# Two projections taken by blocks of channels instead of by output tiles, and six filler matmuls fewer, in an eight-core transformer block

## The chip, the cores and the metric

The kernel runs on the eight cores of one Trainium2 chip. Each core works on one element of the batch, and no core waits for another. The time is the device time of the slowest core, in microseconds (us). Each core has a matmul engine (TensorE, PE in the profile, with its weight loads as PEld), a vector engine (VectorE, DVE), an activation engine (ScalarE, ACT), a general engine (GpSimd, POOL) and a queue engine that only issues transfers (SyncE, SP). They run their own instruction streams and meet in semaphores. A matmul reads on-chip memory and accumulates in banks of 128 x 512 floats; ACT and DVE read these banks and write results back to on-chip memory.

## The reference

For each batch element x is 256 tokens by 256 channels, and a context has 77 tokens:

```
x  = layernorm(x0)
a  = LN(cross_attention(x, ctx) @ co + x) * g + be        16 heads of 16 channels
b  = LN(self_attention(a, a)   @ so + a) * g + be         keys: a @ sk + sk_b
c  = LN(gelu(b @ fi + fi_b)    @ fo + b) * g + be         fi: 256 x 1024, fo: 1024 x 256
x1 = x0 + c;   x1 = x1 + fp8_linear(layernorm(x1))
x2 = x1 + masked_cross_attention(layernorm(x1), ctx) @ lo
out = x2 + top-2-of-8 experts(layernorm(x2))
```

The change touches the second attention's keys (`a @ sk`) and the first two of four 256-column parts of `b @ fi`, those of the first phase. Every sum has 256 channels, which the kernel takes as two blocks of 128 (KC = 2).

## The kernel before, in words

Everything of one element stays on chip. The 256 tokens lie in two tiles of 128 rows, called streams 0 and 1; where a tensor is transposed (channels on the partitions) stream s also stands for output channels s x 128 to s x 128 + 127. Every stream has a ring of three accumulation banks and one further bank, `obank`, in which outputs are summed. The order of all phases is one list written by hand, `SCHEDULE`, which every engine walks through; each takes from it what it has to do. A phase that fills a ring bank is a job: TensorE raises `bank_full`, the reader raises `act_read` or `dve_read`, and the bank is free again for the third job after.

Ahead of both places stands the same chain of a layer normalization. DVE takes the statistics of the two streams (L834, L839), POOL their reciprocal roots (L538), DVE writes the normalized rows `Z` (L862), and TensorE transposes each stream in two 128 x 128 pieces (phase `z_t`, L1223). Then the features are written to `feat`, channels on the partitions, with gain and bias: by ACT for stream 0 (L651) and by DVE for stream 1 (L877), each in two instructions, one for each block k of 128 channels. After normalization 2 a rounded copy `feat_hi` comes first (ACT L644, DVE L871), then `feat`, then DVE takes the difference `feat_lo` (L886), because the feed forward product is split into high and low parts that TensorE runs in a faster format: hi x hi and hi x lo in L1433, lo x hi in L1447.

The keys of the second attention (phase `("k", 1)`, L1225 to L1240) are the first consumers of `feat` there: TensorE waits until both streams are read out of the banks (`features`), which is signalled with the second block, and then makes for each output tile s the products of k = 0 and k = 1, with all 256 tokens on the free side. The queries follow in the same way, then stackings of heads (L1289, L1294). The feed forward product (phase `("ffn1", 0)`, L1421 to L1449) waits for `feat_rounded` of both streams, also signalled with the second block, and makes eight matmuls into stream 0's bank, eight into stream 1's, then the low parts bank by bank. ACT applies GELU (L755), DVE splits the result (L1020, L1022).

Where TensorE would be idle the kernel runs fillers: `keep_up` (L1175) multiplies a constant tile into the bank that is about to be written, as often as the table `KEEP_UP` says, 8 times ahead of the keys and 7 times ahead of the feed forward product. Their results are overwritten. In the profile they are L1177.

Of the kernel before, what the change touches and what calls it, by code (L numbers as in the profile page):

```python
# [19 lines left out]
P = 128  # L20
S, D = 256, 256
# [8 lines left out]
KC = D // P  # L30
# [10 lines left out]
STREAMS = (0, 1)  # L41
# [202 lines left out]
for _ph in SCHEDULE:  # L244
# [3 lines left out]
    for _s in STREAMS:  # L248
        for _e in jobs_of(_ph, _s):
# [4 lines left out]
KEEP_UP = {  # L254
    ('z_t', 0): (24, 0), ('q', 0): (4, 0), ('mx', 0, 0): (0, 1), ('mt', 0, 3): (1, 0),
    ('ot', 0, 1): (0, 0),
    ('ao_t', 0): (1, 0), ('z_t', 1): (13, 0), ('k', 1): (8, 0), 
# [3 lines left out]
    ('ot', 2, 1): (0, 0), ('ao_t', 2): (2, 0), ('z_t', 6): (13, 0), ('router',): (1, 0),  # L261
# [1 line left out]

SIGNALS = ("stored", "bank_full", "dve_read", "act_read", "dve_step", "act_step", "pool_step", "hi_ready",
           "var_ready", "z_ready", "resid_ready", "x_biased", "pv_done", "o_full", "o_read_0", "o_read_1",
           "fp16_ready", "feat_rounded", "feat_split", "gelu_split", "x_copied", "logits_ready", "expl_ready", "weights_ready",
           "stack_ready", "wt_full", "wt_copied", "bias_full", "bias_read", "x_summed")


# [35 lines left out]
def build(nc, x, ctx_in, mask0, mask1, mask1_t, weights, w8_t, cols, rows, router_t, router_b, b_experts,  # L305
          constants, out):
    ex = ExitStack()
    with ex:
# [64 lines left out]
        feat = sb("feat", [P, KC, S])  # L373
# [75 lines left out]
        def weight_parts(name, k, a, b):  # L449

            at = W_COLS[name][0] - SPLIT_FIRST + k * W_COLS[name][1]
            return w_hi[:, at + a:at + b], w_lo[:, at + a:at + b]
# [156 lines left out]
        def _(eng):  # L609
# [6 lines left out]
            for ph in SCHEDULE:  # L616
# [19 lines left out]
                elif name == "z_t":  # L636
# [4 lines left out]
                    if n == 2:  # L641

                        for k in range(KC):
                            ins = a_.activation(feat_hi[:, k, tile(s)], b[:, k * P:(k + 1) * P], ACT.Identity,  # L644
                                                scale=col[:, G_SO + k:G_SO + k + 1], bias=col[:, E_SO + k:E_SO + k + 1])
                            ins.then_inc(c.counted("feat_rounded" if k == KC - 1 else "act_step", s), 1)
                    if n in (1, 2):

                        g_, e_ = (G_CO, E_CO) if n == 1 else (G_SO, E_SO)
                        for k in range(KC):  # L650
                            ins = a_.activation(feat[:, k, tile(s)], b[:, k * P:(k + 1) * P], ACT.Identity,  # L651
                                                scale=col[:, g_ + k:g_ + k + 1], bias=col[:, e_ + k:e_ + k + 1])
                            ins.then_inc(c.counted("act_read" if k == KC - 1 else "act_step", s), 1)
                    else:
                        ins = a_.activation(feat[:, :, tile(s)], b[:, 0:KC * P].rearrange("p (k t) -> p k t", k=KC), ACT.Copy)
                        ins.then_inc(c.counted("act_read", s), 1)
# [148 lines left out]
        def _(eng):  # L805
# [17 lines left out]
            for ph in SCHEDULE:  # L823
# [40 lines left out]
                elif name == "z_t":  # L864
# [4 lines left out]
                    if n == 2:  # L869
                        for k in range(KC):  # L870
                            ins = v.tensor_scalar(feat_hi[:, k, tile(s)], b[:, k * P:(k + 1) * P], col[:, G_SO + k:G_SO + k + 1],  # L871
                                                  col[:, E_SO + k:E_SO + k + 1], ALU.mult, ALU.add)
                            ins.then_inc(c.counted("feat_rounded" if k == KC - 1 else "dve_step", s), 1)
                    if n in (1, 2):
                        g_, e_ = (G_CO, E_CO) if n == 1 else (G_SO, E_SO)
                        for k in range(KC):
                            ins = v.tensor_scalar(feat[:, k, tile(s)], b[:, k * P:(k + 1) * P], col[:, g_ + k:g_ + k + 1],  # L877
                                                  col[:, e_ + k:e_ + k + 1], ALU.mult, ALU.add)
                            ins.then_inc(c.counted("dve_read" if k == KC - 1 else "dve_step", s), 1)
                    else:  # L880
                        ins = v.tensor_copy(feat[:, :, tile(s)], b[:, 0:KC * P].rearrange("p (k t) -> p k t", k=KC))
                        ins.then_inc(c.counted("dve_read", s), 1)
# [265 lines left out]
        def _(eng):  # L1148
# [21 lines left out]
            def fill(ins, s, ph, k=0):  # L1170
                assert filled[s] == JOB_OF[ph] + k
                filled[s] += 1
                ins.then_inc(c.counted("bank_full", s), 1)
# [30 lines left out]
            for ph in SCHEDULE:  # L1204
# [8 lines left out]
                elif name in ("z_t", "z_fp8"):  # L1213
                    n = 4 if name == "z_fp8" else ph[1]
                    for s in STREAMS:
                        b = free(s, ph)
                        keep_up(s, ph, b)
                        if n == 0 and s == 0:
                            eng.wait_ge(const_in, 16)
                        if c.news("z_ready", s, Z_COUNT[n]):  # L1220
                            eng.wait_ge(sems["z_ready"][s], Z_COUNT[n])
                        for k in range(KC):
                            last = tr(b[:, k * P:(k + 1) * P], Z[:, s, k * P:(k + 1) * P], ident)  # L1223
                        fill(last, s, ph)
                elif name in ("q", "k", "qk"):  # L1225
                    for i, at, wide, bias in projected(ph):
                        weights_of(ATT[ph[1]]["w"] + "qk"[i])
# [192 lines left out]
                                last.then_inc(c.counted("o_full", s), 1)  # L1420
                elif name == "ffn1":  # L1421
                    eng.wait_ge(ffn_lo_ready, SPLITS_FI)
                    for s in STREAMS:
                        if c.news("feat_rounded", s, 1):
                            eng.wait_ge(sems["feat_rounded"][s], 1)
                    def rounded_part(s):
                        b = free(s, ph)
                        for m in range(2):
                            f = FB // 2 * s + 2 * ph[1] + m
                            for k in range(KC):  # L1430
                                for i, part in enumerate(weight_parts("fi", k, f * P, (f + 1) * P)):

                                    mm(b[:, m * S:(m + 1) * S], part, feat_hi[:, k, :], start=m == k == i == 0, stop=True, skip_group_check=True)  # L1433
                    if ph[1] == 0:
                        for s in STREAMS:
                            rounded_part(s)
                    for s in STREAMS:
                        b = free(s, ph)
                        if ph[1] == 1:
                            rounded_part(s)  # L1440
                        for t in STREAMS:
                            if c.news("feat_split", t, 1):
                                eng.wait_ge(sems["feat_split"][t], 1)
                        for m in range(2):
                            f = FB // 2 * s + 2 * ph[1] + m
                            for k in range(KC):
                                last = mm(b[:, m * S:(m + 1) * S], weight_parts("fi", k, f * P, (f + 1) * P)[0], feat_lo[:, k, :],  # L1447
                                          start=False, stop=True, skip_group_check=True)
                        fill(last, s, ph)  # L1449
# [137 lines left out]
```

## Time and profile before

| | |
|---|---|
| median of 3 runs | 135.17 us (134.68 to 137.37) |
| profiled execution | 134.59 us |
| span of its slowest core, core 6 | 132.8 us (all cores: 132.0 to 132.8) |
| PE busy / on the chain that ended last | 93% / 54% |
| DVE | 62% / 22% |
| POOL | 38% / 11% |
| ACT | 46% / 4% |
| fillers (L1177) in the whole kernel | 137 records, 24.0 us |

The span runs from the first to the last instruction of a core; the profiled time is 1.8 us longer than the span of the slowest core. The busy share of an engine says how much it does, fillers with it. The chain that ended last is followed back from the last instruction, at each step to what released it, and says what the end waited for.

### The profile page before, as it was taken

Reading aid. Unit: us, or ns where it says so; the run is one execution under the profiler, and the core shown is the slowest. Engines: PE = TensorE matmul, PEld = TensorE weight load, DVE = VectorE, ACT = ScalarE, POOL = GpSimd, SP = SyncE. Lnnn points to the kernel's source line nnn. Section 1 sums busy time; section 2 is a strip of 40 time slices with the busy share of each in tenths; the row PEclk is TensorE's granted clock in tenths of the full one; section 3 lists DMA queues with packets and bytes.
Section 4 is the critical chain, followed back from the end, with each engine's and each line's share of the span. In section 5 each row is a group of like instructions: output and inputs, shape, how many; then the busy total and the mean of one; then the engine's idle time right before and its main releaser. Section 6 shows DMA issues by size and latency. Waiting matters only on the chain.

```text
span 132.8 us, 2620 instructions; the slowest of 8 cores (132.0 to 132.8 us)
## 1 busy us (share of the span) xinstructions
PE 123.2 (93%) x979; PEld 101.6 (76%) x979; DVE 82.4 (62%) x251; ACT 60.7 (46%) x136; POOL 50.6 (38%) x93
## 2 busy tenths in 40 slices
PE   6987999989999999998999998899999998999990
PEld 6877997468897876657899997799776667887680
DVE  2426384356356997373666999753384485679882
ACT  4324518759367179665237706465604651140100
POOL 8600438005999551000570002625012799640000
PEclk9999999999999999999999999999999999999999
DMA  3989999830000008900000000000000000000002
GB/s 101 171 226 355 332 360 291 296 127 0 0 0 0 7 0 299 332 9 0 0 0 5 0 0 0 0 5 0 2 0 0 5 0 0 0 0 0 5 0 79
DMA packets 3920, 9.98 MB, mean 75 GB/s; under 512 B 1247, under 2 KB 2244, under 8 KB 3268
## 3 DMA queue, kind: packets, MB, share of 16 engines
q1 hardware_dynamic: 3764, 9.80, 23.1%
q8 instruction: 8, 0.13, 0.4%
q10 hardware_dynamic: 144, 0.02, 0.1%
q14 instruction: 4, 0.03, 0.1%
HBM read 9.55 MB, written 0.26 MB: 74 GB/s over the span
## 4 chain that ended last, share of the span: by engine, by line
PE 54%; DVE 22%; POOL 11%; ACT 4%; issue 4%; DMA 3%; DVEq 0%; POOLq 0%
POOL w_lo L575 8%; PE ring L1187 7%; PE ring L1177 5%; PE ring L1294 5%; PE ring L1289 4%; PE obank L1198 4%; PE ring L1321 3%; DVE Z L862 3%; DMA X<-in_x 3%; PE obank L1187 3%; PE ring L1363 2%; PE ring L1223 2%; PE obank L1418 2%; PE ring L1355 2%; PE ring L1324 2%
## 5 line engine op out<-in xcount | busy, mean ns | idle before, releaser
L1177 PE MATMUL ring<-busy 128*128 128x256 f32 x137 | 24.0, 322 | 1.8 <-POOL busy L511 1.1
L1177 PEld LDWEIGHTS ring<-busy 128*128 128x128 f32 x137 | 20.2, 214 | 2.7 <-POOL busy L511 1.1
L721 ACT ACTIVATE probs<-ring 77x512 f32<-77x512 f32 (+1 forms) x32 | 17.1, 605 | 6.0 <-PE ring L1363 5.8
L948 DVE TENSOR_REDUCE mxv<-ring 128x2 f32<-128x512 f32 x16 | 9.8, 685 | 2.1 <-PE ring L1324 2.1
L538 POOL TENSOR_TENSOR rstd<-mv,half_neg 128x1 f32<-128x1 f32 x6 | 3.3, 554 | 19.0 <-DVE mv L839 19.0
L667 ACT ACTIVATE q_hi<-ring,col 128x256 fp32r<-128x256 f32 (+1 forms) x12 | 5.1, 424 | 11.7 <-PE ring L1187 11.4
L575 POOL TENSOR_TENSOR w_lo<-w,w_hi 128x512 fp32r<-128x512 f32 x8 | 10.1, 1298 | 0.0
L921 DVE SCALAR_TENSOR_TENSOR q_lo<-ring,col,q_hi 128x256 fp32r<-128x256 f32 (+1 forms) x12 | 4.9, 419 | 7.9 <-ACT q_hi L667 7.7
L540 POOL TENSOR_TENSOR rstd<-mv,half_neg 128x2 f32<-128x2 f32 x4 | 2.8, 701 | 17.3 <-DVE mv L846 17.3
L1289 PE MATMUL ring<-q_hi,sel 128*128 128x256 f32 (+1 forms) x48 | 9.4, 292 | 0.0
L556 POOL CAST mpad<-mxv 128x8 fp32r<-128x8 f32 x12 | 2.4, 202 | 17.8 <-DVE mxv L946 12.5
L1294 PE MATMUL ring<-q_lo,sel 128*128 128x256 f32 (+1 forms) x48 | 9.1, 286 | 0.1
L946 DVE TENSOR_REDUCE mxv<-ring 128x4 f32<-128x308 f32 x16 | 6.6, 471 | 3.6 <-PE ring L1321 3.5
L1198 PE MATMUL obank<-probs,Vx 77*17 77x256 f32 (+1 forms) x128 | 8.3, 382 | 0.2 <-ACT probs L721 0.2
L1187 PE MATMUL ring<-feat,w 128*128 128x256 f32 x32 | 7.6, 386 | 0.2
L600 POOL TENSOR_TENSOR w_lo<-w,w_hi 128x512 fp32r<-128x512 f32 x6 | 7.5, 1281 | 0.0
L1355 PE MATMUL ring<-Qs,Ks 64*77 64x256 f32 (+1 forms) x64 | 7.3, 305 | 0.2 <-DVE mxv L948 0.2
L1289 PEld LDWEIGHTS ring<-q_hi,sel 128*128 128x128 f32 x48 | 7.2, 190 | 0.3
L1294 PEld LDWEIGHTS ring<-q_lo,sel 128*128 128x128 f32 x48 | 7.0, 189 | 0.5 <-DVE q_lo L921 0.5
L1418 PE MATMUL obank<-w,ao 128*128 128x256 f32 x24 | 5.9, 388 | 1.3 <-ACT ao L744 1.3
L1363 PE MATMUL ring<-max_t,sel_max 64*77 64x256 f32 (+1 forms) x64 | 6.6, 283 | 0.4 <-DVE max_t L953 0.2
L1187 PEld LDWEIGHTS ring<-feat,w 128*128 128x128 f32 x32 | 5.8, 190 | 1.3 <-issue 0.5
(215 smaller groups left out, 292.6 us busy)
## 6 DMA issues: line engine op xcount, KB each, us to landing
w<-in_weights SPq DMA_DIRECT2D x4, 1024.0 KB, 12.4
w<-in_weights SPq DMA_DIRECT2D x6, 256.0 KB, 9.2
w<-in_weights SPq DMA_DIRECT2D x2, 768.0 KB, 12.1
row<-in_rows SPq DMA_DIRECT2D x1, 1408.0 KB, 10.8
X<-in_x SPq DMA_DIRECT2D x1, 256.0 KB, 3.6
w_raw<-in_w_t SPq DMA_DIRECT2D x1, 256.0 KB
out<-X SPq DMA_DIRECT2D x2, 128.0 KB, 1.7
ctx_raw<-in_ctx SPq DMA_DIRECT2D x1, 77.0 KB
```

Of the source, the lines that this page charges most:

```text
L575: g.tensor_tensor(w_lo[:, split_cols(i)], w[:, split_cols(i, SPLIT_FIRST)], w_hi[:, split_cols(i)].bitcast(F32), ALU.subtract).then_inc(ex ...
L600: g.tensor_tensor(w_lo[:, split_cols(i)], w[:, split_cols(i, SPLIT_FIRST)], w_hi[:, split_cols(i)].bitcast(F32), ALU.subtract).then_inc(ff ...
L721: a_.activation(probs[s][0:np_, 2 * (gb % 2) + row_half(s, ph[3]), :], b[0:np_, :], ACT.Exp, scale=QSCALE).then_inc(c.counted("act_read", ...
L948: ins = v.tensor_reduce(mxv[:, gr, :, p, ph[2] // 2 % 2], b[:, :].rearrange("p (t k) -> p t k", t=TT), AX.X, ALU.max)
L1177: mm(b[:, 0:2 * P], busy[:, 0:P], busy[:, :], start=True, stop=True)
L1187: last = mm(o, left(k), right(k), start=first and k == 0, stop=end and k == n - 1)
L1198: last = mm(obank[j][32 * g:32 * g + HD + 1, s * S:(s + 1) * S], Vx[a][s][0:np_, t, 4 * j + g, :], src, start=t == 0 and s == 0, stop=t == ...
L1289: mm(b[:, j * wide:(j + 1) * wide], sel[:, 2 * key, hp, :], q_hi[s][:, int(key), 0:wide], start=first and j == 0, stop=True, skip_group_ch ...
L1294: last = mm(b[:, j * wide:(j + 1) * wide], sel[:, 2 * key + 1, hp, :], q_lo[s][:, int(key), 0:wide], start=False, stop=True, skip_group_ch ...
L1355: mm(b[0:np_, h * S:(h + 1) * S], Ks[a][s][rows, 2 * j + h, t * P:t * P + np_], Qs[s][rows, 2 * j + h, :], start=a != 2 and h == 0, stop=T ...
L1363: last = mm(b[0:np_, h * S:(h + 1) * S], sel_max[rows, h, 0:np_], max_t[rows, gr, :], start=False, stop=True, skip_group_check=True)
L1418: last = mm(obank[s][:, 0:D], ao[:, k, tile(s)], W(wo, k, 0, D), start=False, stop=k == KC - 1, skip_group_check=True)
```

## The change

The keys of the second attention get a branch of their own, which takes the blocks of channels outermost: wait for block 0 of both streams, products of block 0 for both output tiles, wait for block 1, products of block 1, and each bank is signalled full after its second product. The feed forward product's first phase does the same for its sixteen rounded matmuls. For the waits, ACT and DVE signal each half: `feat_rounded` counts every half, and a new signal `feat_half` counts the first half of `feat`. The second phase of the feed forward product (`ph[1] == 1`) now also takes the blocks outermost within each stream, without a wait. The fillers ahead of the keys go from 8 to 5, those ahead of the feed forward product from 7 to 4.

```diff
-    ('ao_t', 0): (1, 0), ('z_t', 1): (13, 0), ('k', 1): (8, 0), 
-    ('ot', 1, 1): (1, 0), ('ao_t', 1): (2, 0), ('z_t', 2): (13, 0), ('ffn1', 0): (7, 0),
+    ('ao_t', 0): (1, 0), ('z_t', 1): (13, 0), ('k', 1): (5, 0), 
+    ('ot', 1, 1): (1, 0), ('ao_t', 1): (2, 0), ('z_t', 2): (13, 0), ('ffn1', 0): (4, 0),
...
 (ACT, z_t; DVE's z_t in the same way)
-                            ins.then_inc(c.counted("feat_rounded" if k == KC - 1 else "act_step", s), 1)
+                            ins.then_inc(c.counted("feat_rounded", s), 1)
...
-                            ins.then_inc(c.counted("act_read" if k == KC - 1 else "act_step", s), 1)
+                            ins.then_inc(c.counted("act_read" if k == KC - 1 else "feat_half", s), 1)
...
 (TensorE)
+                elif ph == ("k", 1):
+
+                    weights_of("sk")
+                    for k in range(KC):
+                        for t in STREAMS:
+                            if k == 0:
+                                if c.news("feat_half", t, 1):
+                                    eng.wait_ge(sems["feat_half"][t], 1)
+                            elif c.unread(t, ("z_t", 1)):
+                                eng.wait_ge(*c.reader(t, ("z_t", 1)))
+                        for s in STREAMS:
+                            last = mm(free(s, ph)[:, 0:S], W("sk", k, s * P, (s + 1) * P), feat[:, k, :], start=k == 0, stop=k == KC - 1)
+                            if k == KC - 1:
+                                fill(last, s, ph)
...
                     eng.wait_ge(ffn_lo_ready, SPLITS_FI)
-                    for s in STREAMS:
-                        if c.news("feat_rounded", s, 1):
-                            eng.wait_ge(sems["feat_rounded"][s], 1)
-                    def rounded_part(s):
+                    def rounded_part(s, k):
                         b = free(s, ph)
                         for m in range(2):
                             f = FB // 2 * s + 2 * ph[1] + m
-                            for k in range(KC):
-                                for i, part in enumerate(weight_parts("fi", k, f * P, (f + 1) * P)):
-
-                                    mm(b[:, m * S:(m + 1) * S], part, feat_hi[:, k, :], start=m == k == i == 0, stop=True, skip_group_check=True)
+                            for i, part in enumerate(weight_parts("fi", k, f * P, (f + 1) * P)):
+
+                                mm(b[:, m * S:(m + 1) * S], part, feat_hi[:, k, :], start=m == k == i == 0, stop=True, skip_group_check=True)
                     if ph[1] == 0:
-                        for s in STREAMS:
-                            rounded_part(s)
+                        for k in range(KC):
+                            for t in STREAMS:
+                                if c.news("feat_rounded", t, k + 1):
+                                    eng.wait_ge(sems["feat_rounded"][t], k + 1)
+                            for s in STREAMS:
+                                rounded_part(s, k)
                     for s in STREAMS:
                         b = free(s, ph)
                         if ph[1] == 1:
-                            rounded_part(s)
+                            for k in range(KC):
+                                rounded_part(s, k)
```

## Rows read from the trace of the kernel before

**Rows 1.** The head of the page.
```profile
span 132.8 us, 2620 instructions; the slowest of 8 cores (132.0 to 132.8 us)
```

**Rows 2.** The page: PE busy; DMA share in 40 slices of 3.3 us; chain by engine.
```profile
PE 123.2 (93%) x979; PEld 101.6 (76%) x979; DVE 82.4 (62%) x251; ACT 60.7 (46%) x136; POOL 50.6 (38%) x93
...
DMA  3989999830000008900000000000000000000002
...
PE 54%; DVE 22%; POOL 11%; ACT 4%; issue 4%; DMA 3%; DVEq 0%; POOLq 0%
```

**Rows 3.** Chain in order of time, first place (start us, length us, what).
```profile
34.27 3.66 PE ring L1187 x16
37.93 0.24 PE ring L1289 x2
...
47.62 1.30 DVE mxv L948 x2
```

**Rows 4.** Chain in order of time, second place.
```profile
79.96 0.67 DVE stats L834 x2
```

**Rows 5.** Timeline of the first place (start, length together, engine, line, count, idle before).
```profile
32.83 0.81 ACT L651 ACTIVATE feat<-ring,col 128x128 f32<-128x128 f32 x2
...
33.05 1.01 PEld L1177 LDWEIGHTS ring<-busy 128*128 128x128 f32 x8
...
33.36 0.73 DVE L877 TENSOR_SCALAR feat<-ring,col 128x128 f32<-128x128 f32 x2 [0.53 <-PE ring L1223]
...
34.21 3.32 PEld L1187 LDWEIGHTS ring<-feat,w 128*128 128x128 f32 x16
...
35.38 0.47 ACT L667 ACTIVATE q_hi<-ring,col 128x256 fp32r<-128x256 f32 x1 [1.74 <-PE ring L1187]
...
36.24 0.47 ACT L667 ACTIVATE q_hi<-ring,col 128x256 fp32r<-128x256 f32 x1 [0.39 <-PE ring L1187]
```

**Rows 6.** Timeline of the second place.
```profile
65.90 0.81 ACT L644 ACTIVATE feat_hi<-ring,col 128x128 fp32r<-128x128 f32 x2 [2.61 <-PE ring L1223]
...
66.14 0.90 PEld L1177 LDWEIGHTS ring<-busy 128*128 128x128 f32 x7
...
66.45 0.73 DVE L871 TENSOR_SCALAR feat_hi<-ring,col 128x128 fp32r<-128x128 f32 x2 [0.53 <-PE ring L1223]
...
67.29 0.19 PEld L1433 LDWEIGHTS ring<-feat_hi,w_hi 128*128 128x128 f32 x1 [0.26 <-issue]
...
67.73 0.75 DVE L886 TENSOR_TENSOR feat_lo<-feat,feat_hi 128x256 fp32r<-128x256 f32 x2
...
69.17 1.01 PEld L1447 LDWEIGHTS ring<-feat_lo,w_hi 128*128 128x128 f32 x8
...
69.96 1.57 ACT L755 ACTIVATE gelu<-ring,col 128x256 f32<-128x256 f32 x4 [2.55 <-PE ring L1447]
...
70.83 0.43 DVE L1020 CAST gelu_hi<-gelu 128x512 fp32r<-128x512 f32 x1 [2.35 <-ACT gelu L755]
```

**Rows 7.** Instructions that write `feat`: duration ns min/median/max.
```profile
L877 DVE TENSOR_SCALAR feat<-ring,col x4: 402/402/410, 33.4 to 67.4; 128x128 f32<-128x128 f32 x4
```

**Rows 8.** Timeline of POOL, 38 to 62 us.
```profile
37.91 5.03 POOL L600 TENSOR_TENSOR w_lo<-w,w_hi 128x512 fp32r<-128x512 f32 x4
...
44.22 0.20 POOL L556 CAST mpad<-mxv 128x8 fp32r<-128x8 f32 x1 [1.29 <-DVE mxv L948]
```

**Rows 9.** Instructions that write `feat_hi`: duration ns min/median/max.
```profile
L871 DVE TENSOR_SCALAR feat_hi<-ring,col x2: 401/405/409, 66.4 to 66.8; 128x128 fp32r<-128x128 f32 x2
```

**Rows 10.** Chain in order of time, POOL's splits of expert weights.
```profile
104.01 10.09 POOL w_lo L575 x8
```

**Rows 11.** Windows of core 0's tail (stretch: length, busy of each engine, granted clock, DMA).
```profile
130.00:131.00 1.00, 0.00 (x0) 0.00 (x0) 0.27 (x1) 0.00 (x0) 0.00 (x0) 1.00 0.37 131
131.00:132.80 1.80, 0.00 (x0) 0.00 (x0) 0.00 (x0) 0.00 (x0) 0.00 (x0) 0.62 0.21 73
```

**Rows 12.** Window of core 6, same columns.
```profile
84.00:86.00 2.00, 1.48 (x12) 1.15 (x12) 1.38 (x6) 0.21 (x2) 1.47 (x3) 1.00 0.00 0
```

More of the change, by code:

```diff
@@ L265 @@
            "var_ready", "z_ready", "resid_ready", "x_biased", "pv_done", "o_full", "o_read_0", "o_read_1",
-           "fp16_ready", "feat_rounded", "feat_split", "gelu_split", "x_copied", "logits_ready", "expl_ready", "weights_ready",
+           "fp16_ready", "feat_half", "feat_rounded", "feat_split", "gelu_split", "x_copied", "logits_ready", "expl_ready", "weights_ready",
            "stack_ready", "wt_full", "wt_copied", "bias_full", "bias_read", "x_summed")
@@ L872, in _ @@
                                                   col[:, E_SO + k:E_SO + k + 1], ALU.mult, ALU.add)
-                            ins.then_inc(c.counted("feat_rounded" if k == KC - 1 else "dve_step", s), 1)
+                            ins.then_inc(c.counted("feat_rounded", s), 1)
                     if n in (1, 2):
@@ L878, in _ @@
                                                   col[:, e_ + k:e_ + k + 1], ALU.mult, ALU.add)
-                            ins.then_inc(c.counted("dve_read" if k == KC - 1 else "dve_step", s), 1)
+                            ins.then_inc(c.counted("dve_read" if k == KC - 1 else "feat_half", s), 1)
                     else:
```

## The prediction

> **What bounds the kernel now.** I read the head of the page first: all eight cores lie within 132.0 and 132.8 us, so one can stand for all, and the rows are of the slowest, core 6 [rows 1]. The page gives TensorE (PE) 93% of the span as busy, but the chain that ended last gives it 54%, VectorE (DVE) 22%, GpSimd (POOL) 11% [rows 2]. Much of that busy time is filler matmuls, so the busy share can't say what an edit is worth; the chain can, at the two places that the change touches. The chain of waits in order of time shows both the same way: two transposes of the second row tile, fillers, and then the real product, the keys at 34.27 us [rows 3] and the feed forward block, which feeds a run of DVE work up to the statistics at 79.96 us [rows 4].
>
> What the chain hides is that the fillers do not hold either product back. The timeline of the first place [rows 5] has eight filler weight loads from 33.05 us, lasting 1.01 us together: (1.01 - 0.19) / 7 = 0.117 us apart, so a next load could start at 33.05 + 8 x 0.117 = 33.99 us. The first load of the keys starts at 34.21. DVE writes the second tile's features in two halves from 33.36 us, 0.73 us for both, done at 34.09. The keys start 0.12 us after that: they wait for DVE's second half. At the second place [rows 6] the seven fillers let the next load go at 66.14 + 7 x 0.118 = 66.97, DVE's rounded halves end at 66.45 + 0.73 = 67.18, and the load starts at 67.29, 0.11 us later and after 0.26 us of idle. So both starts are set by the second half of DVE's copy.
>
> **Part 1, the keys.** The product for channel block 0 of both output tiles now waits only for the first halves. DVE's first half takes 0.402 us [rows 7] and so ends at 33.36 + 0.40 = 33.76; ACT's two halves are over at 32.83 + 0.81 = 33.64 [rows 5] and don't decide. With the same 0.12 us of delay the first load goes at 33.88 instead of 34.21: 0.33 us earlier. The five fillers that are left free the queue at 33.05 + 5 x 0.117 = 33.64, so they don't hold it; TensorE idles 0.24 us there instead of about 0.22. The wait for block 1 comes after two of the eight products; ACT's roundings of the key and query banks start 0.86 us apart, which makes 0.43 us a product [rows 5], so it is reached at 33.88 + 0.86 = 34.74, 0.5 us after the second half is ready. It costs nothing.
>
> The order within the phase delays one thing. The first bank of keys is now full after three products instead of two, so ACT gets it at 35.38 - 0.33 + 0.43 = 35.48, 0.10 us later, and the second bank 0.33 us earlier, at 35.91; ACT's two roundings of 0.47 us then follow on each other (35.48, 35.95) and are over at 36.42. Their first reader on TensorE, the stacking of the keys, stands behind the queries at 37.93 - 0.33 = 37.60 [rows 3]. DVE's low parts follow by 0.5 us each and end near 37.0, and the first is wanted only later. That is covered by the query products; without them it would cost 0.10 us.
>
> Does the 0.33 us survive to the next place? From 37.93 on the chain runs over TensorE, with one stretch of DVE maxima (47.62 us, 1.30 us) that TensorE's scores feed [rows 3]. The one job on a clock of its own is POOL's splitting of the feed forward weights: four pieces from 37.91 us, 5.03 us, done at 42.94. It is followed by the maxima at 44.22, after 1.29 us of idle that DVE ended [rows 8]. Pulled 0.33 us forward these still find POOL free with 0.96 us to spare. I take the full 0.33 us. Bounds: nothing gained if some unseen cover holds the start, and 3 x 0.117 = 0.35 if the fillers were what counted; I take 0.33 because the two DVE durations give it directly.
>
> **Part 2, the feed forward block.** The first rounded half takes 0.405 us (mean of the two, 0.401 and 0.409 [rows 9]) and ends at 66.45 + 0.405 = 66.86; ACT's are over at 65.90 + 0.81 = 66.71. The first load goes at 66.97 instead of 67.29: 0.32 us earlier. Four fillers end their slots at 66.14 + 4 x 0.118 = 66.61, so there is 0.36 us of idle where there was 0.26. The wait for the second half follows after eight records of 0.117 us, at 67.91, 0.6 us after the half is there. All sixteen are through at 69.17 - 0.32 = 68.85, and next stand the products with the low part of the features. DVE finishes these at 67.73 + 0.75 = 68.48, usable at 68.60 [rows 6]: 0.25 us of room, so this step too comes 0.32 us earlier. Were that room gone, DVE's low parts would be late next.
>
> Behind it: GELU at 69.96 waits for TensorE (2.55 us idle before it), DVE's first rounding of it at 70.83 waits for ACT (2.35 us) [rows 6], and DVE then works almost without a break until the statistics at 79.96 [rows 4]. All of it shifts.
>
> **What could be anchored in time.** The change moves no DMA. The expert weights come in the busy slices 15 to 17 of the page, 50 to 60 us, and nothing of DMA is on the chain in the middle of the span [rows 2, 4]; they are used from 81 us on. The last long piece, POOL's eight splits of expert weights from 104.01 us (10.09 us), starts behind DVE's maxima of the same stage [rows 10] and shifts too.
>
> **The six fillers** cost nothing to take away unless they keep the clock up. The rows say they need not: core 0 has TensorE at 0.00 busy in 130 to 131 us, after its last matmul, and still a granted clock of 1.00; the fall, 0.62, shows in the last 1.8 us [rows 11]. And in 84 to 86 us TensorE was busy for 1.48 of 2 us at 1.00, a thinner stretch than either place will be [rows 12]. The new gaps are 0.24 and 0.36 us. The Trainium skill, page "TensorE: Matmul & The Clock Gate", Part 1, says that half clock is the default and that only recent activity of TensorE lifts it, and its Part 4 adds that transposes don't count as activity in the same way. By that rule, which speaks against this change, the fillers beside the transposes are what holds the clock, and the time would be that of the fourth rival below, 138.0 us, where by the rows it is that of the sum. The trace agrees with Part 1 in the tail alone, and how transposes count no row here shows.
>
> **The sum.** 0.33 + 0.32 = 0.65 us. The profiled execution took 134.59 us with a span of 132.8 us, so it would come to 133.94; the median shown is 135.17, which would give 134.52. The four times at hand are 134.59, 134.68, 135.17 and 137.37, closest together at their low end. I place the forecast between the two, at 134.3 us.
>
> **The rivals.**
> First, one or both gains are swallowed (10%). Where: room of 0.25 us before the low parts of the features, room of 0.96 us on POOL. For it: DVE and ACT carry a fourth of the chain, and a chain inferred from semaphores can miss a joint wait. Against it: each reader had idle time that ended with the shifted work. Time: 134.6 to 135.2.
> Second, the change doesn't do what it says (2%): the first half's signal might not come earlier, since both halves are issued back to back, 0.33 us apart. The start times of the two DVE instructions speak against it. Then only the reordering is left: no change, 135.2.
> Third, more than the sum (3%): a shift that makes a buffer free in time elsewhere, as at the 1.30 us of maxima at 47.62. Half of that again would be 1.3 us in all, 133.6.
> Fourth, slower (3%): TensorE falls to the lower of its two levels at one of the thinned places. At the keys, the key and query products (3.66 us on the chain [rows 3]) would take twice as long: 134.3 + 3.7 = 138.0 us. It decides from the point where 0.65 + 2.7 = 3.35 us of product run at half clock. The rows of the clock above stand against it. The rule of "TensorE: Matmul & The Clock Gate" in the Trainium skill, cited with the fillers, is the one by which it would come.
>
> **How the numbers follow.** The forecast case has 82%. A measurement of this kernel can't tell less than about 2%, 2.7 us, from no change. Slower than that is the fourth case, and 1% for a median with more scatter, such as the 137.37 shown: 4% in all; faster than that, below 132.5 us, would need four times the sum, 1%; the rest, 95%, is within. Three of the four times lie within 0.6 us, so the low end is the profiled sum less another 0.5, 133.4; the high end takes in the swallowed gain and the same scatter, 135.7.
>
> **What would show it.** After: first load of the keys 0.12 us after DVE's first half, 0.33 us ahead of its second end; the wait at block 1 without idle; ACT's two key roundings back to back; the first product of the feed forward block 0.12 us after the first rounded half, and GELU 0.65 us earlier against the start of the span, as far as the stages ahead of 33 us are alike. Statistics at 79.3 instead of 79.96. Granted clock 1.00 until the tail. Wrong would be: idle on TensorE ahead of the products with the low features, POOL named as releaser between 43 and 48 us, or a granted clock below 1 at 33 to 38 or 67 to 70 us.

## The result: 0.5% faster, by the two steps of the sum

With 21 runs of each kernel the median is 134.13 us (133.88 to 149.64) after the change and 134.78 us (134.42 to 137.87) before it; the ratio is 0.9953, 95% interval 0.9937 to 0.9968. That is 0.65 us by the medians and 0.63 us by the ratio, where the sum said 0.65. The interval goes from 0.43 to 0.85 us, so that the size agrees to 0.02 us is in part luck. The interval of the ratio leaves out 1, so there is a gain; it is well below 2%, so of the three chances "within 2%" was the one that came. The two longest runs, 148.87 and 149.64 us, had two cores each at a mean granted clock of 0.82 to 0.86 and the others near 1.00; such runs of 144 us and more, which the ratios here and below leave out and the medians don't, were 6 of 10 without a filler at the two places (median 150.06 us), 6 of 12 by row tiles and 2 of 6 with all fillers, against 4 of 35 of the kernel before on that chip, and what brings them was not found.

The profiled execution of the changed kernel took 134.18 us; its slowest core in that run is core 0. Head, PE's busy share and chain by engine of its page:

```profile
span 132.3 us, 2610 instructions; the slowest of 8 cores (131.7 to 132.3 us)
...
PE 122.4 (93%) x973; PEld 100.6 (76%) x973; DVE 82.3 (62%) x251; ACT 60.8 (46%) x136; POOL 50.6 (38%) x93
...
PE 54%; DVE 22%; POOL 11%; ACT 4%; issue 4%; DMA 3%; DVEq 0%; POOLq 0%
```

Six matmuls fewer, and the same shares as in [rows 2]: shares don't show a gain of half a percent. Intervals do. All of them are taken from DVE's first write of the features, because the stages ahead of it, which the change doesn't touch, can lie some tenths of a microsecond apart from one execution to the next (this instruction starts at 33.36 us in [rows 5] and at 33.48 us here; over the eight cores of each run it is 32.59 to 33.36 before and 32.89 to 33.50 after).

First place, timeline of the changed kernel (start, length together, engine, line, count, idle before):

```profile
33.17 0.65 PEld L1177 LDWEIGHTS ring<-busy 128*128 128x128 f32 x5
...
33.48 0.73 DVE L877 TENSOR_SCALAR feat<-ring,col 128x128 f32<-128x128 f32 x2 [0.53 <-PE ring L1223]
...
34.00 1.59 PEld L1236 LDWEIGHTS ring<-feat,w 128*128 128x128 f32 x8 [0.18 <-issue]
...
35.60 0.91 ACT L667 ACTIVATE q_hi<-ring,col 128x256 fp32r<-128x256 f32 x2 [1.85 <-PE ring L1236]
```

The first load of the keys comes 34.00 - 33.48 = 0.52 us behind DVE's first instruction; in [rows 5] it was 34.21 - 33.36 = 0.85. DVE's first half is over at 33.48 + 0.40 = 33.88, so the delay from there is again 0.12 us, but now from the first half. The eight key records (L1236) follow in one piece, 1.59 us of loads without a break, so the wait for block 1 costs nothing. ACT's two roundings stand as one row of 0.91 us: the first bank, 2.12 us behind the feature write where it was 2.02, is 0.10 us late, and the second is rounded right behind it.

Second place:

```profile
65.92 0.54 PEld L1177 LDWEIGHTS ring<-busy 128*128 128x128 f32 x4
...
66.23 0.73 DVE L871 TENSOR_SCALAR feat_hi<-ring,col 128x128 fp32r<-128x128 f32 x2 [0.53 <-PE ring L1223]
...
66.76 0.19 PEld L1443 LDWEIGHTS ring<-feat_hi,w_hi 128*128 128x128 f32 x1 [0.30 <-issue]
...
67.52 0.75 DVE L886 TENSOR_TENSOR feat_lo<-feat,feat_hi 128x256 fp32r<-128x256 f32 x2
...
68.64 1.01 PEld L1462 LDWEIGHTS ring<-feat_lo,w_hi 128*128 128x128 f32 x8
...
69.42 1.57 ACT L755 ACTIVATE gelu<-ring,col 128x256 f32<-128x256 f32 x4 [2.23 <-PE ring L1462]
```

Here the first load is 0.53 us behind DVE's first rounded half (0.84 in [rows 6]), the low products 2.41 us behind it (2.72), GELU 3.19 (3.51). And the chain in order of time carries it to the end of the stage and beyond:

```profile
79.42 0.68 DVE stats L834 x2
...
103.47 10.12 POOL w_lo L575 x8
```

The statistics stand 13.19 us behind the rounded half, 13.51 in [rows 4, 6]; POOL's splits 37.24 us, 37.56 in [rows 6, 10]. Nothing gives the time back: from DVE's first feature write to the last instruction of a core it is 99.43 us before and 98.81 us after, in the medians of the eight cores, 0.62 us less.

### The profile page after: what moved, and what is told of

It is laid out like the page before. It is cut to its first block, busy times and chain, and to the rows that moved or that the text cites. A ratio compares the mean times of both kernels' runs of the same rounds, so it can differ in the third digit from the quotient of the medians.

```text
span 132.3 us, 2610 instructions; the slowest of 8 cores (131.7 to 132.3 us)
## 1 busy us (share of the span) xinstructions
PE 122.4 (93%) x973; PEld 100.6 (76%) x973; DVE 82.3 (62%) x251; ACT 60.8 (46%) x136; POOL 50.6 (38%) x93
## 4 chain that ended last, share of the span: by engine, by line
PE 54%; DVE 22%; POOL 11%; ACT 4%; issue 4%; DMA 3%; DVEq 0%; POOLq 0%
POOL w_lo L575 8%; PE ring L1187 6%; PE ring L1308 5%; PE ring L1177 4%; PE ring L1303 4%; PE obank L1198 4%; PE ring L1335 3%; DVE Z L862 3%; DMA X<-in_x 3%; PE obank L1187 3%; PE ring L1377 3%; PE ring L1223 2%; PE obank L1432 2%; PE ring L1369 2%; PE ring L1338 2%
## 5 line engine op out<-in xcount | busy, mean ns | idle before, releaser
L1177 PE MATMUL ring<-busy 128*128 128x256 f32 x131 | 23.2, 323 | 1.8 <-POOL busy L511 1.1
L1177 PEld LDWEIGHTS ring<-busy 128*128 128x128 f32 x131 | 19.5, 216 | 2.7 <-POOL busy L511 1.1
L1198 PE MATMUL obank<-probs,Vx 77*17 77x256 f32 (+1 forms) x128 | 8.3, 382 | 0.2 <-ACT probs L721 0.2
L953 DVE CAST max_t<-obank 128x256 fp32r<-128x256 f32 x6 | 2.5, 423 | 7.1 <-PE obank L1352 7.1
L1369 PEld LDWEIGHTS ring<-Qs,Ks 64*77 64x77 f32 (+1 forms) x64 | 4.3, 163 | 3.2 <-issue 2.4
```

The source lines that it names most:

```text
L1177: mm(b[:, 0:2 * P], busy[:, 0:P], busy[:, :], start=True, stop=True)
L1198: last = mm(obank[j][32 * g:32 * g + HD + 1, s * S:(s + 1) * S], Vx[a][s][0:np_, t, 4 * j + g, :], src, start=t == 0 and s == 0, stop=t == ...
L1369: mm(b[0:np_, h * S:(h + 1) * S], Ks[a][s][rows, 2 * j + h, t * P:t * P + np_], Qs[s][rows, 2 * j + h, :], start=a != 2 and h == 0, stop=T ...
```

## The experiments

For each run the same intervals were read from the timeline of every core; the table has the median of the eight. "Keys" and "rounded" are the first real load behind DVE's first feature write and behind its first rounded half, "between" is the distance of these two DVE instructions, "low" and "stats" stand behind the second of them ("stats" is the first row of the timeline, which is some 0.1 us ahead of the piece in the chain above), and "end" is the last instruction of the core behind the first of them. All in us.

| kernel | keys | between | rounded | low | stats | end | ratio to before (95%) |
|---|---|---|---|---|---|---|---|
| before | 0.84 | 33.08 | 0.84 | 2.72 | 13.42 | 99.43 | 1 |
| the change | 0.53 | 32.76 | 0.53 | 2.39 | 13.10 | 98.81 | 0.9953 (0.9937 to 0.9968) |
| keys alone | 0.53 | 32.75 | 0.85 | 2.72 | 13.41 | 99.11 | 0.9973 (0.9924 to 1.0022) |
| feed forward alone | 0.84 | 33.08 | 0.53 | 2.39 | 13.08 | 99.10 | 1.0019 (0.9968 to 1.0070) |
| order, all fillers | 0.63 | 32.87 | 0.53 | 2.39 | 13.09 | 98.91 | 0.9967 (0.9901 to 1.0032) |
| fillers alone | 0.84 | 33.07 | 0.85 | 2.71 | 13.40 | 99.43 | 0.9997 (0.9938 to 1.0057) |
| no fillers there | 0.53 | 32.86 | 0.52 | 2.39 | 13.09 | 98.92 | 0.9954 (0.9912 to 0.9997) |
| none from the norm on | 0.53 | 34.44 | 0.52 | 3.51 | 14.63 | 101.99 | (137.45 us, median of 4) |
| late low parts | 0.52 | 32.73 | 0.52 | 2.79 | 13.48 | 99.50 | (one run, 140.47 us) |
| by row tiles | 0.04 | 32.30 | 0.03 | 2.75 | 13.44 | 98.71 | 0.9943 (0.9910 to 0.9976) |

The times of the experiments scatter more than what most of them should tell apart; the intervals within the traces repeat to some 0.02 us, and on these the conclusions rest. The "end" repeats nearly as well (most cores of a run lie within 0.1 us) and carries the sum by itself: 0.32 us less with the keys alone, 0.33 us less with the feed forward product alone, 0.62 us less with both. In the profiled executions the scatter of the times lies ahead of the two places: in the run of 140.47 us core 0 reached DVE's first feature write at 39.11 us, most of the others near 33.

**The keys alone.** The feed forward product waits for both halves again and has seven fillers:

```diff
-    ('ffn1', 0): (4, 0)
+    ('ffn1', 0): (7, 0)
...
-                        for k in range(KC):
-                            for t in STREAMS:
-                                if c.news("feat_rounded", t, k + 1):
-                                    eng.wait_ge(sems["feat_rounded"][t], k + 1)
-                            for s in STREAMS:
-                                rounded_part(s, k)
+                        for s in STREAMS:
+                            if c.news("feat_rounded", s, KC):
+                                eng.wait_ge(sems["feat_rounded"][s], KC)
+                        for s in STREAMS:
+                            for k in range(KC):
+                                rounded_part(s, k)
```

> The kernel with the change at the keys alone (blocks outermost, five fillers); the feed forward product waits for both rounded halves again and has its seven fillers. If the two places add up independently, as the sum of the prediction has it, the first load of the keys starts 0.33 us earlier against DVE's first half than before and the time falls by 0.33 us, 0.25% (ratio 0.9975). If the gain at the keys were swallowed on the way (POOL or DVE between 38 and 62 us) the ratio is 1.000 and the features of the feed forward stage start no earlier.

The keys have the whole of their gain (0.84 to 0.53) and it arrives at the next place in full (33.08 to 32.75); the feed forward stage is as before, although the order of its matmuls within a bank and that of its second phase are still the new ones: these cost and bring nothing. The ratio, 0.9973, fits but its interval holds 1 too.

**The feed forward product alone.** `('k', 1)` back to 8 fillers and to the common branch.

```diff
-    ('k', 1): (5, 0)
+    ('k', 1): (8, 0)
...
-                elif ph == ("k", 1):
+                elif ph == ("k", -1):
```

> The kernel with the change at the feed forward product alone (four fillers); the keys are as before, with eight fillers. Independent places: 0.32 us less, ratio 0.9976. If the keys carry the whole gain of the change: ratio 1.000, and the statistics of the third normalization stand as far behind DVE's first rounded half as before, 13.51 us.

By the trace the mirror image: keys 0.84 and 33.08 as before, then 0.53, 2.39 and 13.08 as in the change. The time did not show it: 1.0019, with an interval that reaches from 0.9968 to 1.0070 and so holds 0.9976 as well as 1. The trace says that the places are independent, and its last instruction comes 0.33 us earlier than before; the time of this run alone would not.

**The new order with all fillers of before.** `('k', 1): (8, 0)` and `('ffn1', 0): (7, 0)` in the changed kernel.

> The changed kernel with the eight and seven fillers of before. Theory: the fillers now decide at the keys. Their slots end 0.11 us after the first half is usable (33.99 against 33.88 us in the times of the kernel before), so the keys gain 0.22 instead of 0.33 us; at the feed forward product seven slots end at 66.97, just when the first half is usable, so the whole 0.32 us stays. Sum 0.54 us, ratio 0.9960. Rival, the gain comes from taking fillers away: no gain, 1.000.

Its timeline on core 0, both places:

```profile
33.01 1.01 PEld L1177 LDWEIGHTS ring<-busy 128*128 128x128 f32 x8
33.95 1.60 PEld L1236 LDWEIGHTS ring<-feat,w 128*128 128x128 f32 x8
...
65.88 0.90 PEld L1177 LDWEIGHTS ring<-busy 128*128 128x128 f32 x7
66.72 0.19 PEld L1443 LDWEIGHTS ring<-feat_hi,w_hi 128*128 128x128 f32 x1
```

The key loads now follow on the eight fillers at the fillers' own pitch, 33.01 + 8 x 0.117 = 33.95, with no idle: here, and only here, the fillers decide. The keys keep 0.21 of their 0.31 us (0.63), the feed forward product all of its gain (0.53). So the new order brings the gain, and three fillers had to go at the keys to let the other 0.10 us through; the three at the second place held nothing back.

**The fillers alone.** The same numbers of fillers as in the change, 5 and 4, in the kernel before.

> The kernel before with five and four fillers at the two places and nothing else changed. Theory: the starts wait for DVE's second half, so the time stays, ratio 1.000, TensorE idles about 0.57 us instead of 0.22 at the keys and about 0.6 instead of 0.26 at the feed forward product, granted clock 1.00. Rival, fewer fillers bring the gain: 3 x 0.117 us at each place, ratio 0.995. Rival, fewer fillers cost the clock: granted clock below 1 at 34 to 38 or 67 to 70 us and a time above 136.

All intervals are those before, ratio 0.9997. Core 7 shows the same starts behind more idle:

```profile
33.04 0.65 PEld L1177 LDWEIGHTS ring<-busy 128*128 128x128 f32 x5
34.19 1.81 PEld L1187 LDWEIGHTS ring<-feat,w 128*128 128x128 f32 x9 [0.50 <-issue]
...
66.12 0.54 PEld L1177 LDWEIGHTS ring<-busy 128*128 128x128 f32 x4
67.28 0.19 PEld L1433 LDWEIGHTS ring<-feat_hi,w_hi 128*128 128x128 f32 x1 [0.61 <-issue]
```

**No filler at the two places**, `('k', 1): (0, 0)` and `('ffn1', 0): (0, 0)` in the changed kernel.

> The changed kernel with no filler at all ahead of the keys and of the feed forward product (0 and 0 instead of 5 and 4). Theory: the starts wait for DVE's first halves, 0.53 us behind its first instruction, with or without fillers; all intervals stay, granted clock 1.00, ratio to the kernel before 0.995 as with the change. Rival, the fillers hold the clock: TensorE then has 0.8 us of idle at each place instead of about 0.3, the granted clock falls below 1 behind one of them, and the time rises to 136 us or more.

The starts, the low parts and the statistics are as in the change, with granted clocks of 0.997 to 1.000 on all cores of the profiled run and 0.80 us of idle ahead of the keys and 0.81 us ahead of the feed forward product (core 0). The remaining nine fillers hold neither start, and the clock stays without them in this execution. One interval is not as in the change: the distance to the next place is 32.75 or 32.76 us on four cores, but 0.2 us longer on two and 0.49 us longer on two, which makes the 32.86 of the table. It is lost 23 us behind the keys, where the weight loads of the second attention's product with the values (L1198) pause without a wait that the profile shows, at a granted clock of 1.00. Cores 1 and 0:

```profile
56.78 1.43 PEld L1198 LDWEIGHTS obank<-probs,Vx 128*17 128x17 f32 x32 [0.17 <-issue]
...
56.98 0.56 PEld L1198 LDWEIGHTS obank<-probs,Vx 128*17 128x17 f32 x14 [0.17 <-issue]
57.94 0.98 PEld L1198 LDWEIGHTS obank<-probs,Vx 128*17 128x17 f32 x18 [0.40 <-issue]
```

What makes them pause is not shown. By "end" this kernel is not faster than the change (98.92 against 98.81 us).

**No filler from the projection on.** Also `('z_t', 1): (0, 0)` and `('z_t', 2): (0, 0)` instead of 13.

> As the run without fillers at the two places, and the thirteen fillers of each of the two transposes ahead of them (behind the first and the second output projection) are gone as well: from the end of the projection to the first real product TensorE only has four transposes in some 3.5 us. Theory of the halves: the intervals from DVE's first half stay at 0.53 us; whether the clock falls is what this run is for. If it falls, the products behind it run at the lower level: key and query products would take up to 3.7 us longer, the feed forward matmuls of 0.117 us each twice that, and the ratio is above 1.01. If the thinnest stretches of the kernel before are a guide (1.48 of 2 us busy at 1.00), a gap this long has no row that bears on it; I give the fall 60%.

This is the run in which the slower rival is real. Six of the eight cores fell to a mean granted clock of 0.975 to 0.987. Windows of core 1 (stretch: length, busy of PE, PEld, DVE, ACT, POOL, granted clock, DMA), around the first and the second place:

```profile
32.00:34.00 2.00, 1.30 (x6) 0.83 (x7) 1.22 (x3) 1.30 (x3) 1.82 (x3) 1.00 0.00 0
34.00:36.00 2.00, 2.00 (x8) 1.59 (x7) 0.00 (x0) 0.21 (x1) 1.92 (x3) 0.58 0.00 0
36.00:38.00 2.00, 2.00 (x7) 1.62 (x6) 0.97 (x2) 0.74 (x2) 2.00 (x3) 0.57 0.00 0
...
68.00:70.00 2.00, 1.97 (x11) 2.00 (x12) 1.50 (x5) 0.43 (x2) 1.92 (x2) 0.61 0.00 0
70.00:72.00 2.00, 2.00 (x12) 2.00 (x12) 0.00 (x0) 0.00 (x0) 0.09 (x1) 0.53 0.00 0
```

The granted clock drops less than a microsecond into the products, to 0.50, the lower of its two levels, and comes back under load. In windows of 0.4 us on this core it is 1.00 until 34.20 us, 0.50 from 34.60 to 37.40 and 1.00 again from 37.80, some 3.4 us at half clock in all, while the loads of the query products run until 38.55. What TensorE did before it fell, on core 4:

```profile
29.26 1.67 PE L1432 MATMUL obank<-w,ao 128*128 128x256 f32 x7
32.47 0.96 PE L1223 MATMUL ring<-const,Z 128*128 128x128 f32 x4 [1.54 <-DVE Z L862]
34.04 2.98 PE L1236 MATMUL ring<-feat,w 128*128 128x256 f32 x8 [0.60 <-DVE feat L877]
```

Idle 1.54 us, four transposes, idle 0.60 us; then the eight key records take 2.98 us instead of 1.97. Not every core fell: at the first place five did, and cores 0, 3 and 6 kept 1.00 with the same gaps; at the second place six did, core 3 with them. So the cost can be read within this one execution: 34.44 us between the places where the clock fell and 32.75 where it did not, 1.69 us, and 14.63 against 13.08 to the statistics, 1.55 us (137.45 us in all, the kernel before 135.03 on the same chip). The first product still starts 0.52 to 0.53 us behind DVE in both. The Trainium skill, page "TensorE: Matmul & The Clock Gate", Part 1, says that the full clock has to be earned by recent activity of TensorE; this run agrees with it, with 0.50 granted behind these gaps, in the place that the fourth rival named, though not through the six fillers that the change took away.

**Later low parts.** A reduction on DVE with an unused result, ahead of `feat_lo`, in the changed kernel:

```diff
+                        v.tensor_reduce(delay[:, :], w8_raw[:, :, :], AX.X, ALU.max)
                         for s in STREAMS:
                             eng.wait_ge(*c.reader(s, ph))
                             v.tensor_tensor(feat_lo[:, :, tile(s)], ...
```

> The changed kernel with one extra reduction of 128x512 on DVE (about 0.6 us, result unused) ahead of the low parts of the features. Theory: the low parts have 0.25 us of room ahead of their products, so these start 0.35 us later than in the changed kernel: 2.39 + 0.35 = 2.74 us behind DVE's first rounded half, with idle on TensorE ahead of them, while the first rounded product stays at 0.53 us. Rival, more room than that (another wait has the products already): 2.39 us stays. Rival, no room: 2.39 + 0.6 = 3.0 us.

On core 4, DVE's low parts and the products that read them:

```profile
66.99 0.67 DVE L885 TENSOR_REDUCE delay<-w_raw 128x2 f32<-128x512 f32 x1
...
67.59 0.80 DVE L888 TENSOR_TENSOR feat_lo<-feat,feat_hi 128x256 fp32r<-128x256 f32 x2
...
68.50 1.00 PEld L1464 LDWEIGHTS ring<-feat_lo,w_hi 128*128 128x128 f32 x8 [0.33 <-issue]
```

The low parts are ready at 67.59 + 0.80 = 68.39 and the load follows 0.11 us later, behind idle that was not there. Ready is 2.68 us behind the rounded half (65.71 on this core), in the changed kernel 67.52 + 0.75 - 66.23 = 2.04: 0.64 us later. The products moved by 2.79 - 2.39 = 0.40. The room was 0.24 us, where the prediction had 0.25. The last instruction of the cores comes 0.69 us later than in the change (99.50 against 98.81); the 0.3 us beyond the 0.4 at the low parts come in behind the statistics, and their cause was not looked for.

**By row tiles**, a step beyond the change: block 0 starts on stream 0's 128 tokens before stream 1's are there.

```diff
+                    for t in STREAMS:
+                        if c.news("feat_half", t, 1):
+                            eng.wait_ge(sems["feat_half"][t], 1)
+                        for s in STREAMS:
+                            mm(free(s, ph)[:, tile(t)], W("sk", 0, s * P, (s + 1) * P), feat[:, 0, tile(t)], start=t == 0, stop=True, skip_group_check=True)
+                    for t in STREAMS:
+                        if c.unread(t, ("z_t", 1)):
+                            eng.wait_ge(*c.reader(t, ("z_t", 1)))
+                    for s in STREAMS:
+                        fill(mm(free(s, ph)[:, 0:S], W("sk", 1, s * P, (s + 1) * P), feat[:, 1, :], start=False, stop=True, skip_group_check=True), s, ph)
...
 (feed forward product)
+                        for t in STREAMS:
+                            if c.news("feat_rounded", t, 1):
+                                eng.wait_ge(sems["feat_rounded"][t], 1)
+                            for s in STREAMS:
+                                rounded_part(s, 0, t)
```

> A step further than the change: channel block 0 is also taken by row tiles, stream 0's 128 tokens as soon as ACT's first half is there, then stream 1's, then block 1 with all 256 tokens; two fillers at either place. At the keys a product of 128 tokens is two records of 0.136 us (as in the value products), so block 0 takes 1.09 us instead of 0.87 but starts 0.50 us earlier: 0.28 us less than the change. At the feed forward product the start is 0.5 us earlier; if a matmul with 128 columns goes every 0.07 us, the rounded part is over 0.38 us earlier, and the low parts of the features then decide at 0.25 us earlier. Sum 0.53 us less than the change, ratio to the kernel before 0.991. Rival: weight loads bound the short matmuls at 0.11 us, then the feed forward product ends 0.3 us later than in the change, and the sum is near that of the change, 0.995. The trace tells them apart by the distance of these matmuls.

The starts came 0.49 us (keys) and 0.50 us (rounded) earlier. What became of that differs. The expectation was too low at the keys (0.28 us) and had the wrong sign at the feed forward product (0.25 us earlier); there its rival, 0.3 us later because the short matmuls go no faster than 0.11 us, is what came. Core 6: the keys, then the first rounded load with 128 columns, the first with 256, which is the seventeenth, and the low products behind eight of these:

```profile
33.60 0.97 PEld L1232 LDWEIGHTS ring<-feat,w 128*128 128x128 f32 x8
34.49 0.73 PEld L1237 LDWEIGHTS ring<-feat,w 128*128 128x128 f32 x4
...
65.88 0.19 PEld L1443 LDWEIGHTS ring<-feat_hi,w_hi 128*128 128x128 f32 x1
...
67.66 0.19 PEld L1443 LDWEIGHTS ring<-feat_hi,w_hi 128*128 128x128 f32 x1
...
68.60 1.00 PEld L1466 LDWEIGHTS ring<-feat_lo,w_hi 128*128 128x128 f32 x8
```

The rounded matmuls, each with a weight load of its own, go every (67.66 - 65.88) / 16 = 0.111 us with 128 columns and every (68.60 - 67.66) / 8 = 0.117 with 256: the load looks like what paces them, though it was not measured by itself. In the keys a 256-column product is two records 0.22 us apart, so halving the columns halves the time (0.89 us for the eight records of block 0, 0.86 for the two whole products; 1.09 had been expected, from value products at 0.136 us a record): the distance to the next place fell by 32.76 - 32.30 = 0.46 us. In the rounded products halving the columns halves nothing: block 0 takes 1.78 us instead of 0.94, against 0.50 gained, and the low products come 2.75 - 2.39 = 0.36 us later. The sum, 0.10 us, stands at the last instruction too (98.71 against 98.81) and is within the intervals of the two ratios. By these traces row tiles at the keys alone would be worth another 0.46 us; that kernel was not run, so it is not shown.

## Why the prediction held, and where it missed

*What bounds the start.* DVE's second half, not the fillers: shown by the run with fewer fillers and the old order (no change) and by the one with the new order and all fillers (all of the gain at the feed forward product, 0.21 of 0.31 us at the keys). With eight fillers at the keys these do decide, for the other 0.10 us.

*Part 1*, 0.33 us: the interval fell from 0.85 to 0.52 on the profiled cores, 0.31 to 0.32 in the medians of the eight, and 0.32 to 0.33 us reached the next place. The late first bank came as worked out, 0.10 us, and was hidden by the query products. *Part 2*, 0.32 us: 0.31 to 0.32 at the first load and 0.32 at the statistics. The room behind the low parts is 0.24 us by experiment, 0.25 in the text. POOL's room was not tested by itself; between 38 and 62 us nothing was lost in the runs with the new keys, but for the pause in the run without fillers there.

*The rivals.* Swallowed gain: excluded by the intervals and by each place alone. No earlier signal: excluded by the starts 0.12 us behind the first half. More than the sum: no place after these gave more, the last instruction comes 0.62 us earlier. The slower one: its mechanism is real and was sized at 3.7 us for one place, but the run that made it happen lost 1.69 and 1.55 us at the two, because the clock is back after some 3.4 us: the products done in that time lose half of it, where the prediction let all 3.66 us of them take twice as long. Its cause was misplaced too. Six fillers fewer, or the other nine as well, did not bring the clock down in the profiled runs, where the thirteen of each normalization were left; without these too it fell. That the thirteen are needed while the others are there was not run, so it is not shown.

*The gaps.* TensorE's idle was forecast as 0.24 and 0.36 us, counted from the end of the fillers' slots; the trace, which counts from the end of the last load, shows 0.18 and 0.30. Counted in the prediction's way they are 0.24 and 0.37, so this held.

*What missed is the level.* The sum was set against two anchors, the profiled execution (133.94) and the median of three runs (134.52), and I put 134.3 between them. With 21 runs the median before is 134.78, not 135.17, and 134.78 - 0.65 is the measured 134.13 to the hundredth. The term that was off is the 135.17: one of its three runs was 137.37, which left the upper of the other two as the median. The profiled run stood closer to the mass of the runs and should have weighed more. The forecast was 0.17 us high, a quarter of the effect itself.

## What to carry to other kernels

When two instructions write the operand of a product in two blocks of the summed dimension, put that dimension outermost and let the product start on the first block: the gain is the distance of the two writes (0.33 us here) and can be read from the trace ahead of the edit, provided the next wait stays covered. Before counting on it, compare when the fillers' slots end with when the operand is there; take away as many as reach past the new start, and look also for those further ahead, in the longest stretch without real products: here the clock stayed up with them and fell without them. Splitting the free dimension as well pays where a matmul of half the columns takes half the time, as in the keys, and loses where it goes no faster, as in the rounded products; measure that first.

## What the runs showed that I had not expected

Matmuls of 128 columns in the high/low format go no faster than those of 256: 0.111 against 0.117 us, while the same halving in the four-byte products of the keys took 0.22 to 0.11 us a record. And an idle stretch of 1.54 us, four transposes and 0.60 us more cost the full clock on five of eight cores at the first place and on six at the second, for some 3.4 us, while the same 0.60 us behind the transposes, with fillers ahead of them, cost it on none. Last, the run without fillers at the two places had TensorE's loads pause 0.2 to 0.5 us on four cores, 23 us behind the place of the edit and at full clock: with a few matmuls less something far behind them moved, by a cause that is not known.
